# Attention over 4096 keys: value products in bursts of two groups, head sums and shift placed directly ahead of a burst

## What was changed

A head is now issued in four blocks of two groups. A block has four scores and four halves of maxima, in the order score, half, score, half and so on, and then both groups' `mix` one behind the other. `total` of the previous head moves from behind group 2 to the first block, between its scores and its burst; `shift` of the next head moves from behind the `mix` in group 5 to the third block, again between the scores and the burst. The last group's `mix` now stands in its own head and not in the next one.

```diff
-                for g in range(GROUPS):
-
-                    d, k = divmod(AHEAD + g, NMAX)
-                    d += 1
-                    for i in range(2):
-                        if g < GROUPS - 1:
-                            score(layer, it, u, 2 * (g + 1) + i)
+                for m in range(GROUPS // 2):
+                    for i in range(4):
+                        n, g = 4 * m + 2 + i, 2 * m + i // 2
+                        if n < SCORES:
+                            score(layer, it, u, n)
                         elif left >= 1:
-                            score(layer, *ahead[1], i)
-                        if left >= d:
-                            maxima(layer, *ahead[d], k, [i])
-                        if i == 0:
-                            if g >= 1:
-                                mix(layer, it, u, g - 1)
-                            elif not first:
-                                mix(layer, it if u else it - 1, (u - 1) % NBUF, GROUPS - 1)
-                            if g == 5 and left >= 1:
-                                shift(layer, *ahead[1])
-                    if g == 2 and not first:
+                            score(layer, *ahead[1], n - SCORES)
+                        d, k = divmod(AHEAD + g, NMAX)
+                        if left >= d + 1:
+                            maxima(layer, *ahead[d + 1], k, [i % 2])
+                    if m == 0 and not first:
                         total(H * layer + head - 1)
+                    if m == 2 and left >= 1:
+                        shift(layer, *ahead[1])
+                    for g in (2 * m, 2 * m + 1):
+                        mix(layer, it, u, g)
...
-                mix(layer, H // NBUF - 1, NBUF - 1, GROUPS - 1)
                 total(H * layer + H - 1)
```

## The program it belongs to

```python
q = (query @ Wq).reshape(b, nq, H, HD).transpose(0, 2, 1, 3)   # 256 queries, H = 16, HD = 16
k = (key @ Wk).reshape(b, nk, H, HD).transpose(0, 2, 1, 3)     # 4096 keys
v = (value @ Wv).reshape(b, nk, H, HD).transpose(0, 2, 1, 3)
attn = jnp.einsum('bhqd,bhkd->bhqk', q, k) * SCALE
attn = jax.nn.softmax(attn, axis=-1)
x = jnp.einsum('bhqk,bhkd->bhqd', attn, v)
```

## Baseline

| What | Value |
|---|---|
| median of three runs | 797.94 us (794.55 to 800.29) |
| profiled execution, span | 796.1 us |
| TensorE matmuls busy | 701.9 us (88%) |
| VectorE busy | 539.3 us (68%) |
| ScalarE busy | 429.5 us (54%) |
| `score` matmuls / `maxima` matmuls / `mix` matmuls | 199.4 / 199.4 / 162.0 us |
| exponentials, 512 of 128 x 512 | 284.6 us |
| TensorE busy in 200 to 300 us | 100 of 100 us, granted clock 1.00 |
| spacing of two blocks of 512 columns in the stream of scores and maxima | 0.22 us |
| a `mix`: start of its first four matmuls, of its second four | 221.44, 221.66 us |

### Profiler output for the unedited kernel

One profiled execution on the slowest core, in us unless ns is written; L12 is line 12 of the kernel. 1 busy time (PEld: TensorE's weight loads), 2 busy tenths in 40 slices (PEclk: granted clock), 3 DMA queues, 4 the chain that ended last, 5 costly groups with the idle time before them and its releaser, 6 DMA issues.

```text
span 796.1 us, 14476 instructions
## 1 busy us (share of the span) xinstructions
PE 701.9 (88%) x5281; PEld 408.5 (51%) x5281; DVE 539.3 (68%) x836; ACT 429.5 (54%) x776; POOL 63.7 (8%) x84
## 2 busy tenths in 40 slices
PE   5989983359999999998687899999999987669998
PEld 4878870024444444443465244444444434369997
DVE  5847652528888888871357788888888715467885
ACT  4434540037777777776133376777777753326653
POOL 2212120000000000000000000000000041210000
PEclk9999995559999999999698799999999987869999
DMA  5486572101121211464100011212111020022440
GB/s 191 150 201 205 148 246 69 66 16 50 62 63 63 65 56 67 112 151 146 62 32 0 1 55 62 67 59 64 61 64 51 2 80 0 1 80 81 158 158 14
DMA packets 45146, 65.27 MB, mean 82 GB/s; under 512 B 11168, under 2 KB 36392, under 8 KB 42024
## 3 DMA queue, kind: packets, MB, share of 16 engines
q1 hardware_dynamic: 45096, 64.60, 26.1%
HBM read 51.28 MB, written 13.24 MB: 81 GB/s over the span
## 4 chain that ended last, share of the span: by engine, by line
PE 78%; DVE 7%; SPq 5%; DMA 5%; ACT 3%; issue 2%; POOL 0%; DVEq 0%; ACTq 0%
PE psum L1263 76%; SPq L448 4%; DMA arena<-ones_bf 2%; DVE mx L968 2%; DMA arena<-in_ctx 2%; PE psum L1282 1%; ACT pbuf L668 1%; DMA k_parts<-arena 1%; DVE pbuf L1095 1%; PE psum L1314 1%; DMA q_parts<-qsp 1%; DVE rs L859 0%; DVE x L1052 0%; SPq L405 0%; POOL arena L568 0%
## 5 line engine op out<-in xcount | busy, mean ns | idle before, releaser
L968 DVE TENSOR_REDUCE mx<-psum 128x1 f32<-128x1024 f32 x256 | 312.0, 1224 | 102.1 <-PE psum L1263 99.9
L668 ACT ACTIVATE pbuf<-psum 128x512 f32<-128x512 f32 x512 | 284.6, 596 | 164.8 <-PE psum L1263 164.2
L1263 PE MATMUL psum<-arena,qst 96*128 96x512 bf16 x512 | 199.4, 399 | 21.5 <-DMA arena<-k_parts 17.1
L1263 PE MATMUL psum<-qst,arena 98*128 98x256 bf16 (+1 forms) x1024 | 199.4, 279 | 18.2 <-DMA arena<-ones_bf 16.9
L1263 PE MATMUL psum<-pbuf,vst 128*17 128x256 f32 x2048 | 162.0, 388 | 0.3
L1263 PEld LDWEIGHTS psum<-qst,arena 98*128 98x128 bf16 x1024 | 79.3, 101 | 151.9 <-ACT pbuf L668 92.1
L1263 PEld LDWEIGHTS psum<-pbuf,vst 128*17 128x17 f32 x2048 | 34.0, 95 | 80.7 <-issue 68.3
L1263 PEld LDWEIGHTS psum<-arena,qst 96*128 (+1 forms) x512 | 48.9, 99 | 41.4 <-issue 15.9
L554 POOL COPY vst<-values 128x512 f32<-128x512 f32 (+1 forms) x32 | 20.5, 644 | 496.9 <-PE psum L1263 494.3
L638 ACT ACTIVATE arena<-psum,zero_col 128x512 bf16<-128x512 f32 x16 | 11.0, 688 | 39.8 <-PE psum L1263 39.8
L1263 PE MATMUL psum<-x_hi,expert_hi 128*128 128x256 f32 x144 | 30.6, 295 | 0.1
(11 more groups left out here) (196 smaller groups left out, 905.6 us busy)
## 6 DMA issues: line engine op xcount, KB each, us to landing
k_parts<-arena SPq DMA_DIRECT2D x16, 768.0 KB, 4.3
arena<-k_parts SPq DMA_DIRECT2D x32, 384.0 KB
arena<-k_parts SPq DMA_DIRECT2D x32, 256.0 KB
arena<-in_ctx SPq DMA_DIRECT2D x8, 512.0 KB, 5.2
arena<-k_parts SPq DMA_DIRECT2D x32, 128.0 KB
expert_raw<-in_L_ffn_gate_w SPq DMA_DIRECT2D x4, 512.0 KB, 3.6
expert_raw<-in_L_ffn_up_w SPq DMA_DIRECT2D x4, 512.0 KB, 4.5
expert_raw<-in_L_ffn_down_w SPq DMA_DIRECT2D x4, 512.0 KB, 5.6
```

Of the source, the lines that this page charges most:

```text
L668: nc.scalar.activation(pbuf[:, g % NBUF, n % 2 * BANK:(n % 2 + 1) * BANK], bank(n % 2), ACT.Exp, scale=SCALE).then_inc(probs, 1)
L968: nc.vector.tensor_reduce(mx[:, u % 2, k:k + 1], psum[:, b:b + 2, :].rearrange("p b n -> p (b n)"), AX.X, ALU.max).then_inc(max_part, 1)
L1263: return nc.tensor.matmul(o, lhsT, rhs, start=start, stop=stop, **k)
```

## Timing with the edit

The kernel now needs 2.7% more time.

The change makes the kernel slower: 815.3 us (median of four runs, 812.85 to 824.25) against 796.25 us (median of four runs, one more than in the table above), a ratio of 1.0268 (95% interval 1.0196 to 1.034), or 19 us. The profiled execution of after took 812.85 us with a span of 811.1 us (before: span 796.1 us). These two spans differ by only 15.0 us, because this execution of after reached its first exponential 3.9 us sooner (164.78 against 168.69 us), ahead of everything that the change touches. The number of instructions is the same, 14476.

What follows compares the result with a forecast made beforehand. TensorE was taken as the limit. Losses of 13 us over 28 heads and 2 us in heads without maxima, with some coming back, gave plus 12 us: 810 us, between 799 and 821.

Steps and rivals of the forecast that it cites:

- The saving of the burst: On TensorE, two value products in one burst pay entering and leaving once: saves 0.21 us per pair of groups, out of 3.07.
- The waits of the fourth score: In each block, the fourth score starts about 1.6 us after the first, instead of 1.32, on two banks: 0.27 us lost.
- The 13 us for full heads: Attention heads with maxima: 4 times 0.05 and 0.27 make 0.47 us lost per head, over 28 heads 13 us.
- The heads without maxima: Heads with no maxima between scores: lose perhaps 0.25 us in eight pairs or so, another 2 us.
- the remainder: Across the kernel: some of the loss may come back, as sums and shift stand beside a burst, leaving plus 12 us.
- The copy on ScalarE: First pair of a head: copying value sums between exponentials delays the next by 0.27 us, now within the fourth score's wait.
- The places of head sums and shift: Moving both ahead of bursts changes little, since neither waits for anything late; no separate size given.
- The way to the other side: Score banks release sooner, waits shrink to 0.1 us per pair: 13 us back, 785 us; faster by over 1%: chance 0.10.

## Looking back

### Why the prediction was right, and where it was mis-sized

The forecast was 810 us, slower, and the kernel took 815.3 us against 796.25 before. It expected 12 us more; the medians show 19, and the two attentions in the traces 19.7.

**The main cause, shown.** The burst puts four scores in a row without a value product between them, on two score banks. The fourth has to wait until the first two exponentials are through, and that takes 1.61 to 1.93 us from the first score, where TensorE would be there after 1.32. The same instructions with two of the scores placed later in the block, so that the fourth is due after 1.54 us, took 796.43 us, which is 19 us less than the kernel with the change. With exponentials over half their columns the changed kernel took 776.8 us, while the same cut in the kernel before left its full heads at 12.76 us each (792.67 us in all).

**The saving of the burst: right.** The forecast took 0.21 us per pair of value products, from two entries and two exits becoming one. The trace shows 0.23: two value products with their eight blocks of scores and maxima took 3.07 us before, and now take 1.85 us for the eight blocks and the entry, waits left out, and 0.99 for the burst. The Trainium skill's page "TensorEngine Tiling (Array Packing)", under "Key Properties", says that changing the tiling mode, and not only the tile, drains TensorE. The trace agrees as far as it can be seen: from the second pass of a value product, which runs in four column groups, to the next full-width score are 0.34 us instead of 0.22, and from the last full-width block to the next value product 0.31.

**The waits of the fourth score: right in kind and, outside the loop, in size.** The forecast put the fourth score 1.6 us after the first and thus 0.27 us late, in each of the four blocks, and added 0.27 us for the copy in the first one: 1.35 us a head. In the unrolled heads 1.33 us were measured (0.53, 0.26, 0.26 and 0.28), and such a head went from 12.77 to 13.13 us. The eight heads of each layer that are issued in a hardware loop lose 1.61 us (0.62, 0.29, 0.34 and 0.36), and went from 12.76 to 13.38 us. In three of their four blocks the first exponential starts 0.51 us after its score and not 0.43 (220.05 to 220.56 us), and everything behind it slips with it; the last section shows what stands between.

**The 13 us for full heads: met, in part by luck.** The forecast took a loss of 0.47 us a head over 28 heads. Its own terms give 0.51, since 0.27 less 0.21 is 0.06 and not 0.05. Measured were 0.36 us outside the loop and 0.62 in it, 0.52 on average, and 13.9 us in all. Two errors offset each other: the gain was 0.97 us a head and not 0.84 (0.23 a burst, and 0.05 for the sums and the shift), and the loop added 0.25 us to each of its 16 heads.

**The heads without maxima and the remainder: this is where the forecast was too small.** It put 2 us on the heads without maxima, "perhaps" 0.25 us in eight pairs of groups. The last two heads of each layer take 23.08 us instead of 20.20, and this is 5.7 us for both layers. By the code, 14 pairs of groups there lack some or all of their maxima; and such a pair loses 0.35 us (2.88 us instead of 2.53 in the last head), since only the scores themselves lie between the first one and the wait. The forecast also let 3 us come back, since the sums and the shift stand beside a burst, and did not work that figure out. The 0.05 us a head from the sums and the shift are in the head lengths above, and nothing else came back. Of the 7.7 us between 12 and 19.7, the last two heads are 3.7, the 3 us that did not come back 3, and the full heads 0.9.

**The copy on ScalarE: right.** It was forecast to enter the fourth score's wait with 0.27 us in the first block of each head. With the copy moved ahead of that block's first exponential, where ScalarE is idle, the changed kernel took 806.69 us, with looped heads of 13.13 us instead of 13.38 and unrolled ones of 12.86 instead of 13.13.

**The places of head sums and shift: right for this change, by a reason that was too short.** The forecast said that they change little because neither waits for anything late. Moved alone in the kernel before, they gave 793.59 us, a ratio of 0.9972 with an interval that holds 1. But what counts is who waits for them: put behind the bursts they made the changed kernel 835.8 us, since VectorE's queue stops at the cast of the shift (1.21 us idle) and its reductions then hold up the maxima.

**The way to the other side.** The forecast's strongest rival was that the exponentials free the banks sooner and the burst keeps half of its saving, for 785 us. Nothing of this happened: a score starts after the end of the exponential that it needs, not before (first exponential from 224.29 us, 0.60 us long, third score at 224.94). The Trainium skill's page "Perfetto Trace Analysis", under "Optimizing Tensor Performance", "Matmuls", advises rotating independent groups through different PSUM banks, so that emptying one overlaps the matmuls of the next. This kernel agrees with the reason given: two banks hid the exponentials with one value product after every second score (TensorE busy for all of the 130 us from 200 to 330 us) and no longer hid them with four scores in a row (124.51 us of 130).

### What to carry to other kernels

An average load says little about whether a regrouping is free. ScalarE was busy for only 54% of the time, and 1.11 of every 1.53 us here. But a bank is taken for 1.08 us, from the start of a score until its exponential is done and the next score can start (223.86 to 224.94 us). Two banks thus take a score every 0.54 us, while TensorE offers one every 0.44. The value products between the scores were what gave ScalarE its time. Before putting like work together to save a change of mode, write out the start times within one block, with the number of buffers and what they wait for, and place the short operations that another engine's queue stops at (a copy, a cast) where that engine idles. Do the same for the blocks at the end of a loop, where the work between may be missing: here two heads of sixteen brought almost a third of the loss. Spreading the producers by two places was worth as much as the whole loss.

### What the runs showed of the hardware that was not expected

- In a hardware loop, the computing of a semaphore threshold can lie on the critical path. ScalarE waits for the score, and then, before every second exponential, for an earlier value product (`act.wait_ge(mixed, GROUPS * g0 + g - NBUF + 1)`, line 667), which has long been done. In the loop `g0` stands in a register. Between 220 and 224 us, in the first block of a looped head, the trace has the operations on it that compute this threshold:

```profile
L667 ACTq ALU_OP  x2: 35/35/35, 220.5 to 221.6; - x2
```

  The first one starts at 220.48 us, 0.43 us after the score, and the exponential follows at 220.56. Ahead of the exponential at 224.29 us there is none: for that group nothing is added to the product, and the exponential starts 0.43 us after its score. In the unrolled heads the threshold is a constant, and all four blocks have 0.42 to 0.43 us. The kernel before has the same operations in its loop (222.86 us for the exponential at 222.94), but mostly ahead of the second of two exponentials, where the first (222.42 to 223.02 us) hides them. That these 0.08 us are the whole difference of 0.25 us a head is not shown by a run, since none moved the wait.
- Two value products in one burst start their passes without a seam: sixteen matmuls in four column groups show as one stretch of 1.06 us, and the next score starts 0.99 us after the first of them, where one product alone needs 0.56. The second product thus costs 0.43 us.
- A shift of two small matmuls directly ahead of a burst costs almost nothing: it and the burst together take 1.07 us in after (229.18 to 230.25), and the burst alone 0.99.
